# Norm of three batches for the routed experts moved into the front's units, the choice of experts in two halves, the block table shared

**Trace summary.** One profiled execution on the slowest core, in us unless ns is written; L12 is line 12 of the kernel. 1 busy time (PEld: TensorE's weight loads), 2 busy tenths in 40 slices (PEclk: granted clock), 3 DMA queues, 4 the chain that ended last, 5 costly groups with the idle time before them and its releaser, 6 DMA issues. The chain is left out here.

```text
span 921.7 us, 15354 instructions
## 1 busy us (share of the span) xinstructions
PE 754.9 (82%) x5434; PEld 680.1 (74%) x5434; DVE 572.2 (62%) x1330; ACT 419.6 (46%) x793; POOL 294.5 (32%) x230
## 2 busy tenths in 40 slices
PE   4687898999899999745269999994179992999997
PEld 2476797998899998735159999994168881788884
DVE  5434555456446555231859999994578862677775
ACT  2574345444453533075046666662466643433330
POOL 2224221122022212032067778653776100400110
PEclk9798899999899999655579999998599997899999
DMA  5224211120102110096022232322422004200000
GB/s 154 73 55 113 48 33 30 21 51 25 26 2 51 26 25 1 1 298 212 0 57 85 79 89 72 91 60 83 114 69 74 26 26 151 73 20 18 18 21 16
DMA packets 50949, 57.38 MB, mean 62 GB/s; under 512 B 11491, under 2 KB 41283, under 8 KB 50747
## 3 DMA queue, kind: packets, MB, share of 16 engines
q1 hardware_dynamic: 43719, 45.02, 17.1%
q0 software_dynamic: 4960, 11.07, 4.6%
q10 hardware_dynamic: 2196, 0.31, 0.2%
HBM read 42.86 MB, written 13.38 MB: 61 GB/s over the span
## 5 line engine op out<-in xcount | busy, mean ns | idle before, releaser
L73 PE MATMUL front_pj<-front_x_hi,front_w_lo 128*128 128x330 f32 (+1 forms) x320 | 99.3, 310 | 3.3 <-ACT front_key_t L511 1.5
L74 PE MATMUL front_pj<-front_x_lo,front_w_hi 128*128 128x330 f32 (+1 forms) x320 | 95.9, 300 | 0.0
L75 PE MATMUL front_pj<-front_x_hi,front_w_hi 128*128 128x330 f32 (+1 forms) x320 | 95.7, 299 | 0.0
L1465 DVE TENSOR_TENSOR ffn_hid_lo<-h,ffn_hid_hi 128x512 fp32r<-128x512 f32 x50 | 83.0, 1700 | 0.0
L1321 POOL TENSOR_TENSOR ffn_w_lo<-ffn_raw,ffn_w_hi 128x1024 fp32r<-128x1024 f32 x25 | 62.6, 2505 | 40.2 <-ACT ffn_w_hi L1384 25.8
L432 POOL TENSOR_TENSOR front_scratch<-front_query_t,h 128x1100 f32<-128x1100 f32 x16 | 40.5, 2532 | 100.5 <-PE front_att L979 100.5
L1313 POOL DMA_INDIRECT ffn_arena<-y_dram,ffn_gate_source x50 | 56.2, 1123 | 42.9 <-DVE ffn_gate_source L1211 31.2
L2296 DVE SCALAR_TENSOR_TENSOR ffn_acc<-ffn_ob,ffn_gate_cw,ffn_acc 128x256 f32<-128x256 f32 (+1 forms) x126 | 60.9, 483 | 11.8 <-PE ffn_ob L75 8.0
L73 PEld LDWEIGHTS front_pj<-front_x_hi,front_w_lo 128*128 128x128 f32 x320 | 62.5, 195 | 5.3 <-ACT front_key_t L511 2.4
L73 PE MATMUL ffn_ob<-ffn_w_hi,ffn_hid_lo 128*128 128x256 f32 x200 | 58.0, 290 | 7.8 <-POOL ffn_w_lo L1321 3.8
L74 PEld LDWEIGHTS front_pj<-front_x_lo,front_w_hi 128*128 128x128 f32 x320 | 62.4, 195 | 0.2
(11 more groups left out here) (324 smaller groups left out, 2234.0 us busy)
## 6 DMA issues: line engine op xcount, KB each, us to landing
h<-decay_rows_dram SPq DMA_DIRECT2D x16, 550.0 KB, 4.9
ffn_raw<-in_L_ffn_W SPq DMA_DIRECT2D x16, 512.0 KB, 7.8
places_dram<-ffn_arena SPq DMA_DIRECT2D x25, 256.0 KB
y_dram<-ffn_arena SPq DMA_DIRECT2D x4, 550.0 KB
y_dram<-rows SPq DMA_DIRECT2D x4, 550.0 KB
ffn_raw<-in_L_ffn_expert_w SPq DMA_DIRECT2D x8, 256.0 KB, 5.5
ffn_h_rows<-y_dram SPq DMA_DIRECT2D x5, 384.0 KB, 7.5
out<-ffn_out SPq DMA_DIRECT2D x14, 128.0 KB
```

The source lines that it names most:

```text
L73: nc.tensor.matmul(out, w_lo, x_hi, start=first, stop=False)
L74: nc.tensor.matmul(out, w_hi, x_lo, start=False, stop=False)
L75: return nc.tensor.matmul(out, w_hi, x_hi, start=False, stop=last)
L1465: nc.vector.tensor_tensor(hid_lo[i % 2][:, at], hid[i % 2][:, at], hid_hi[i % 2][:, at].bitcast(F32), ALU.subtract).then_inc(lo_done, 1)
```

**Old kernel.**

| what | value |
| --- | --- |
| time, median of three runs | 916.58 us |
| the profiled execution: its own time, its span | 923.46 us, 921.7 us |
| mean granted clock of TensorE in it | 0.898 |
| TensorE busy | 754.9 us (82%) |
| VectorE, ScalarE, GpSimd busy | 572.2, 419.6, 294.5 us |
| TensorE busy in 165 to 240 us and in 240 to 315 us (front, 75 us each) | 70.32, 74.24 us |
| TensorE busy in 400 to 460 us (start of the routed experts), granted clock | 26.57 us, 0.50 |
| median from issue to landing of a 550 KB load (`h<-decay_rows_dram`) | 4.9 us |

**Computes.**

```python
h = h + _L0_attn_ref(_layernorm(h, axis=-1), ...)      # gated linear attention, 8 heads
h = h + _L0_ffn_ref(_layernorm(h, axis=-1), ...)       # routed experts: this stage

# in _L0_ffn_ref
logits = x_flat @ gate_W
gates = jax.nn.softmax(logits, axis=-1)
tk_g, tk_i = jax.lax.top_k(gates, TOP_K)
tk_g = tk_g / (jnp.sum(tk_g, axis=-1, keepdims=True) + 1e-08)
cw = jnp.sum(jax.nn.one_hot(tk_i, E) * tk_g[..., None], axis=1)
out = x_flat
for e in range(E):
    h = jax.nn.relu(x_flat @ W1[e] + b1[e])
    out = out + cw[:, e:e + 1] * (h @ W2[e] + b2[e])
```

**Change tried.** In units p = 0, 1 and 2 of batches 1 to 3 of the front, the batch before is given its statistics, reciprocal deviation, shift and normalisation; the rows are stored in DRAM and added into `rows` there. The stage of the routed experts loads those three batches back (`y_loaded`) and normalises the last one alone; VectorE copies the turned tiles of the first 15, ScalarE those of the last five; there are four buffers in place of two. The weight loads of the experts follow the three row loads at once, the bias loads come last. `choose` runs for tiles 0 to 14, then 15 to 19, each with a PSUM bank of its own. The 0/1 block table gets a place of its own in `h`; ScalarE makes one product from it and GpSimd, not VectorE, the other. In the front `load_raw(4)`, `load_raw(5)`, `load_text(2)` and `load_text(3)` come one unit later or in another order. The embedding's small tiles lie in the same memory as the new output rows; that part is left out below.

```diff
--- before.py
+++ after.py
...
@@ -367,16 +378,23 @@
                     for n in two:
                         sp.dma_start(m.rows[1:1 + NPATCH, (t * TB + n) * NCH], emb[n * NPATCH:(n + 1) * NPATCH, t]).then_inc(emb_placed, 16)
                 load_raw(3)
+                def store_normed(s):
+                    sp.wait_ge(out_normed, (s + 1) * NCH)
+                    sp.dma_start(m.y_dram[s * SP:(s + 1) * SP].rearrange("(c p) d -> p c d", p=CH), out_rows).then_inc(out_stored, 16)
+
                 for u in range(U):
                     if u % PAIRS == 0:
                         store_rows(u // PAIRS)
                     load_sums(u)
-                    if u == 0:
+                    if u == 1:
                         load_raw(4)
                         load_raw(5)
-                    if u == 1:
                         load_text(2)
                         load_text(3)
+                    if u > 2 * PAIRS and u % PAIRS == 1:
+                        store_normed(u // PAIRS - 2)
+                store_normed(B - 2)
+                sp.wait_ge(out_stored, 16 * (B - 1))
 
             @block.gpsimd
             def _(pool):
...
@@ -434,6 +452,10 @@
                     if u == 0:
                         for n in range(4, SPLITS):
                             low_part(n)
+                    if s > 0 and p == 2:
+                        pool.wait_ge(out_normed, s * NCH)
+                        at = of_batch(s - 1)
+                        nc.gpsimd.tensor_tensor(m.rows[:, at], m.rows[:, at], out_rows, ALU.add).then_inc(out_added, 1)
 
             @block.scalar
             def _(act):
...
@@ -544,6 +566,19 @@
                     for h in two:
                         bank = wait_ts(act, u, f"key{h}")
                         nc.scalar.activation(key[:, h].rearrange("t c k -> t (c k)"), bank[0:CH, :], ACT.Copy).then_inc(key_ready, 1)
+
+                def normalise_out(s):
+                    act.wait_ge(out_shift_ready, s + 1)
+                    if s == 0:
+                        act.wait_ge(emb_placed, 64)
+                        act.wait_ge(cls_ready, 1)
+                    else:
+                        act.wait_ge(out_added, s)
+                        act.wait_ge(out_stored, 16 * s)
+                    for c in range(NCH):
+                        t = s * NCH + c
+                        nc.scalar.activation(out_rows[:, c], m.rows[:, t], ACT.Identity, bias=shift[:, t:t + 1],
+                                             scale=rstd[:, t:t + 1]).then_inc(out_normed, 1)
...
@@ -598,8 +633,16 @@
                     keep_keys(u)
                     if ("zt", s + 1) in extra1(u):
                         decay_logs(s + 1)
+                    if s > 0 and p == 1:
+                        act.wait_ge(out_var_ready, s)
+                        nc.scalar.activation(rstd[:, of_batch(s - 1)], mv[:, of_batch(s - 1), 1], ACT.Ln, bias=m.eps[0:CH]).then_inc(out_logv_ready, 1)
+                    if s > 0 and p == 2:
+                        normalise_out(s - 1)
                     for use in key_projections(u):
                         keep(use)
+                    if s > 0 and p == 1:
+                        act.wait_ge(out_logv_ready, s)
+                        nc.scalar.activation(rstd[:, of_batch(s - 1)], rstd[:, of_batch(s - 1)], ACT.Exp, scale=-0.5).then_inc(out_rstd_ready, 1)
                     if u + 1 < U:
                         exponentials(u + 1)
                     for use in extra2(u) + query_projections(u):
...
@@ -843,7 +886,19 @@
                         dve.wait_ge(txt_loaded[s + 2], 48)
                         statistics(s + 3)
                         shifts(s + 3)
+                    if s > 0 and p == 1:
+                        at = of_batch(s - 1)
+                        dve.wait_ge(out_rstd_ready, s)
+                        dve.wait_ge(out_var_ready, s)
+                        nc.vector.scalar_tensor_tensor(shift[:, at], mv[:, at, 0], -1.0, rstd[:, at], ALU.mult, ALU.mult).then_inc(out_shift_ready, 1)
                     mix(u)
+                    if s > 0 and p == 0:
+                        wait_taken(dve, ("O", s - 1, NCH - 1))
+                        take_statistics(range(TILES)[of_batch(s - 1)])
+                        dve.wait_ge(stats_ready, counted[0])
+                        for t in range(TILES)[of_batch(s - 1)]:
+                            last = nc.vector.bn_aggr(mv[:, t], stats[:, t])
+                        last.then_inc(out_var_ready, 1)
                 for c in range(NCH):
                     keep(("O", B - 1, c))
 
...
@@ -1094,27 +1153,29 @@
                                     pattern=[[CH, T]], channel_multiplier=1).then_inc(self.made, 1)
             pool.wait_ge(self.made, self.CONSTANTS + b + 1)
 
-    def logits(self, pe, t, x, bank):
+    def logits(self, pe, t, x, banks):
 
         if t == 0:
             pe.wait_ge(self.loaded, 16)
+        bank = banks[t >= self.EARLY]
         for kc in range(KC):
             last = self.nc.tensor.matmul(bank[0:CH, t * E:(t + 1) * E], x[:, kc], self.w[:, kc],
                                          start=kc == 0, stop=kc == KC - 1)
         last.then_inc(self.logits_ready, 1)
 
     def exponentials(self, act):
-        act.wait_ge(self.shifted_ready, 1)
-        self.nc.scalar.activation(self.ex[:], self.shifted[:], ACT.Exp).then_inc(self.ex_ready, 1)
+        for n, at in enumerate(self.HALVES):
+            act.wait_ge(self.shifted_ready, n + 1)
+            self.nc.scalar.activation(self.ex[:, at], self.shifted[:, at], ACT.Exp).then_inc(self.ex_ready, 1)
 
     def scale_blocks(self, act):
 
         act.wait_ge(self.blocks_ready, 1)
-        self.nc.scalar.activation(self.block_hot[:, :, 0], self.block_hot[:, :, 1], ACT.Copy,
+        self.nc.scalar.activation(self.block_hot[:, :, 0], self.block_is[:], ACT.Copy,
                                   scale=self.part_iota[:]).then_inc(self.scaled_ready, 1)
 
     def ranks(self, pe, within, totals):
-        pe.wait_ge(self.both_ready, 1)
+        pe.wait_ge(self.both_ready, 2)
         both = self.both[:].rearrange("p t e -> p (t e)")
         self.nc.tensor.matmul(within[0:CH, 0:TILES * E], self.before[:], both, start=True, stop=True)
         self.nc.tensor.matmul(totals[0:CH, 0:TILES * E], self.all_ones[:], both, start=True, stop=True).then_inc(self.ranks_ready, 1)
...
@@ -1122,13 +1183,22 @@
     def turn_sources(self, pe, bank):
         n = 2 * TILES // self.PARTS
         for k in range(2 * TILES):
+            if k == 0:
+                pe.wait_ge(self.scaled_ready, 1)
+                pe.wait_ge(self.tiled_ready, 1)
             if k % n == 0:
                 pe.wait_ge(self.hot_ready, k // n + 1)
             last = self.nc.tensor.matmul(bank[:, 0:2 * BLOCKS], self.row_hot[:, k], self.block_hot[:, k].rearrange("p w b -> p (w b)"),
                                          start=k == 0, stop=k == 2 * TILES - 1)
         last.then_inc(self.turned, 1)
 
-    def choose(self, dve, logit_bank, within, totals, source_bank, arena_free):
+    def tile_blocks(self, pool):
+
+        pool.wait_ge(self.blocks_ready, 1)
+        to, hot = (x.rearrange("p (t k) b -> p t k b", k=2) for x in (self.block_hot[:, :, 1], self.block_is[:]))
+        self.nc.gpsimd.tensor_tensor(to, hot, spread(spread(self.tile_iota[:], 2, 2), 3, BLOCKS), ALU.mult).then_inc(self.tiled_ready, 1)
+
+    def choose(self, dve, logit_banks, within, totals, source_bank, arena_free):
         nc, made, T = self.nc, [0], TILES
 
         def link(ins):
...
@@ -1139,29 +1209,31 @@
         def wide(t):
             return spread(t, 2, E)
 
-        dve.wait_ge(self.logits_ready, T)
...
-        nc.vector.tensor_tensor(self.both[:], self.a[:], wide(self.real[:]), ALU.mult).then_inc(self.both_ready, 1)
+        for n, at in enumerate(self.HALVES):
+            dve.wait_ge(self.logits_ready, at.stop)
+            z = logit_banks[n][0:CH, 0:T * E].rearrange("p (t e) -> p t e", e=E)[:, at]
+            link(nc.vector.tensor_reduce(self.top[:, at], z, AX_X, ALU.max))
+            nc.vector.tensor_tensor(self.shifted[:, at], z, wide(self.top[:, at]), ALU.subtract).then_inc(self.shifted_ready, 1)
+            dve.wait_ge(self.ex_ready, n + 1)
+            link(nc.vector.tensor_reduce(self.total[:, at], self.ex[:, at], AX_X, ALU.add))
+            link(nc.vector.reciprocal(self.inv[:, at], self.total[:, at]))
+            link(nc.vector.tensor_tensor(self.g[:, at], self.ex[:, at], wide(self.inv[:, at]), ALU.mult))
+            if n == 0:
+                dve.wait_ge(self.made, self.CONSTANTS + B)
+
+            def pick(src, value, one):
+
+                link(nc.vector.tensor_reduce(value[:, at], src[:, at], AX_X, ALU.max))
+                link(nc.vector.tensor_tensor(self.a[:, at], src[:, at], wide(value[:, at]), ALU.is_ge))
+                link(nc.vector.tensor_tensor(self.b[:, at], self.a[:, at], self.rank[:, at], ALU.mult))
```

(186 more changed lines are left out.)

9 lines of the change are left out of this document (removed).

**Outcome.** The edit hardly moved the run time (-0.27%).

| kernel | time, median | ratio to before, 95% interval |
| --- | --- | --- |
| before | 916.56 us (20 runs) | |
| after | 915.04 us (20 runs) | 0.9973 (0.9962 to 0.9984) |

The kernel is faster by 1.5 us by the medians and by 2.5 us by the ratio. Forecast were 8 us less.

A forecast was written before the change was run, and what follows sets the result against it. The prediction took a serial chain at the routed experts' start, and TensorE in the front's units, to bound the kernel. It summed 916.6 - 16 - 1 + 9 = 908.6 us and predicted 908.5 us, range 902.5 to 916.

The forecast's parts named there:

- the first term of the sum: Opening of the routed experts: both experts of every token would be marked near 424 us instead of 439.80, 16 us gained.
- a serial chain that bounds the kernel: Start of the routed experts: statistics, normalisation, turning, logits, then choice run in series, with nothing keeping TensorE busy.
- the first half: Choice of experts for the first fifteen tiles: about 5.9 us, running from 414 to 420 us.
- The second half: Choice of experts for the last tiles, 40 instead of 160 elements per operation: estimated at 4.3 us.
- the shared block table: Experts' opening: 0 to 2 us gained, since GpSimd's product would probably hold up VectorE's comparisons; 1 us in the sum.
- VectorE's statistics ahead of its masking: Units of batches two to four: 2.2 us of statistics before masking that TensorE awaits, costing about 2 us each time.
- ScalarE's work ahead of evictions: Units of batches two to four: two table loads and a normalisation, costing 0.5 to 1.5 us in each of two units.
- 9 us were put down for the front: Units of batches two to four: total price of inserted VectorE and ScalarE work, 3 x 3 = 9 us.
- The rival that it named: Every inserted operation stalls TensorE nearly in full, 18 us against 15 gained: about 919.6 us; chance of slower 0.11.

**Why the prediction was wrong.**

The main cause of the small result: the change shortened the opening of the routed experts by 13.3 us (69.47 to 56.15), where 17 were forecast, and lengthened the front by 10.7 us, where 9 were forecast (the new front alone, with the old experts' stage, took 928.29 us against 917.61). 2.6 us are left, and 1.5 to 2.5 us were measured. The step that failed is the first term of the sum, the 16 us until the choice of experts is done. The mechanism was right on both sides, and the two sizes were not.

- The start of the routed experts was said to be a serial chain that bounds the kernel, so that what it loses the kernel gains. Right. From the new front alone to the whole change the time fell by 13.3 us by the medians and 12.2 by the ratios, and between these two kernels the chain lost 13.0.
- 16 us were to be gained until the choice is done, that is until VectorE has marked both experts of every token. This term failed: it measured 12.2 us. The turning of the first tile began 6.8 us after the stage's start, not 6.2, and 15 tiles took 16.6 us to their logits, not 16, so the choice began 1.1 us late. The larger part was an order that the forecast did not follow through: on ScalarE the exponential of the first 15 tiles stood behind the copies of the last five turned tiles, and VectorE waited 2.51 us for it; the first half took 8.0 us, not 5.9. With the exponential put between those copies the wait was 0.37 us and the stage 2.4 us shorter. The second half, forecast at 4.3 us, took 4.4.
- 0 to 2 us were expected from the shared block table, since GpSimd would hold up VectorE, and 1 us stood in the sum. Right: 1.1 us. VectorE's four comparisons grew from 5.70 to 9.02 us while GpSimd made its product of 4.62 us.
- VectorE's statistics ahead of its masking, for whose result TensorE waits, were to cost about 2 us in each of three batches. Right. Without them the unit behind them (a unit is one head pair of a batch) was 2.0 us shorter in each batch: 18.18 us against 20.17 in the first, 18.21 against 20.18 in the second (20.18 is from an execution with the same statistics at a granted clock of 1.00), 15.59 against 17.62 in the last. The kernel took 909.8 us.
- ScalarE's work ahead of evictions was to cost 0.5 to 1.5 us in each of two units. Half right. The normalisation cost 1.35 us in the first two batches and 1.3 in the last at full clock; put behind the copies of the turned keys, which free the ring of three PSUM banks, it cost nothing in the first two, and in the last it came back as 1.75 us of waiting in the last unit. The two functions (logarithm and exponential of the variance) left 0.2 us in their unit in the first two batches, under the range: their table loads took the place of loads that the unit had anyway, one ahead of the decay logarithm and one ahead of the exponentials. In the last batch, where both loads were new, 0.5 us stayed.
- 9 us were put down for the front. It measured 10.7 us by the medians and 9.7 by the ratio. At full clock the prices of the units add up to 10.9 us: 6.0 behind the statistics, 0.9 behind the two functions, 4.0 behind the normalisation. Beyond that there were short falls of the granted clock after some of the waits. In the unit from 260.10 to 281.08 us of after, TensorE waited 1.91 us until 265.91; from 266.5 to 269.5 us the granted clock was 0.50, and the unit took 20.98 us, where 20.18 were needed at 1.00. In before that unit ran at 1.00 and took 18.03 us. The end of the front gave some of it back, as told below.

Both misses go one way, 3.7 us less gained and 0.7 to 1.7 us more paid, and together they took away 4.4 to 5.4 of the 8 us forecast. The forecast asked for a small difference of two sums near 17 and 9 us. The rival that it named, 3 x 6 us of stalls, did not happen: two units of a batch took together 3.5, 4.3 and 5.3 us more than before in the profile of after, its falls of the clock among them.

The Trainium skill says in "SBUF — State Buffer", section "SBUF: two separate sides", that GpSimd and a VectorE operation with two SBUF inputs exclude each other for a whole instruction. The trace agrees: the comparisons above gained 3.3 us of length, and a VectorE product that takes 0.73 us alone took 2.0 us beside one GpSimd product and 3.74 us beside two in a row, ending 0.6 us after the second.

The Trainium skill puts a table load in "ScalarE: Activation LUTs", section "What ACT_TABLE_LOAD costs", at about 1283 ns, with a drain of about 1380 ns on top. The load is 1.28 us here; the drain is not seen, since in the opening the activation begins 1.30 us after the load has begun (405.66 and 406.96 us).

**What to carry to other kernels.**

Work that is moved from a stage where the main engine idles into one where it is busy is not free, even on engines that are half idle there: ask of each inserted operation what stands next on its engine and whether the main engine waits for that. The same normalisation cost 1.35 us a batch ahead of the copies that free a ring, and nothing behind them in two batches of three; in the last it delayed an addition on another engine, which cost 1.75 us. So follow what the moved work releases as well. When work is cut into halves so that they overlap, follow the order on every engine of the chain: here one exponential behind five copies made VectorE wait 2.5 us, of which 2.1 could be had back.

**What the runs showed of the hardware.**

In the seven profiles the 25 expert tiles run in one of two rhythms, and the same code of this stage is found in both. In the slower one, GpSimd's products of 2.4 us meet VectorE's subtractions of the hidden rows; before, 461.27 to 641 us:

```profile
L1465 DVE TENSOR_TENSOR ffn_hid_lo<-h,ffn_hid_hi 128x512 fp32r<-128x512 f32 x50 | 83.0, 1700 | 0.0
L1446 DVE TENSOR_TENSOR ffn_w_lo<-ffn_raw,ffn_w_hi 128x1024 fp32r<-128x1024 f32 x25 | 31.8, 1271 | 4.8 <-issue 3.9 <-ACT ffn_w_hi L1378 1.0
```

In the faster they meet the subtraction of the weights; after, 459.21 to 633.3 us:

```profile
L1513 DVE TENSOR_TENSOR ffn_w_lo<-ffn_raw,ffn_w_hi 128x1024 fp32r<-128x1024 f32 x25 | 55.4, 2217 | 5.4 <-issue 2.3 <-ACT ffn_w_hi L1451 2.2
L1532 DVE TENSOR_TENSOR ffn_hid_lo<-h,ffn_hid_hi 128x512 fp32r<-128x512 f32 x50 | 34.6, 732 | 0.0
```

The stage takes 179.7 us in the one and 174.1 in the other. The kernel before was profiled in the slower, the same stage behind the new front in the faster (174.0 us). Of the kernels with the new stage, after, the one with the later normalisation (173.8 us) and the one with that and without the statistics were profiled in the faster, and the one without the statistics alone and the one with the earlier exponential in the slower (179.1 us each). This makes up 5.6 of the 7.2 us between the spans of the two profiles. How often each kernel runs in which rhythm is not known, since one execution of each was profiled; it may well widen the intervals above. What decides between the rhythms was not tried.

The granted clock gave part of the price back at the end of the front, in a stretch that hardly any change touched: the last unit and the output products took 28.33 us at 0.70 in before, 26.83 at 0.75 in after and 25.34 at 0.80 with the new front alone, whose units 4 to 14 are 12.4 us longer than before and the whole front 9.4. A profile of one execution therefore prices the front only to about 2 us.
